# Three of four routed expert blocks get the low part of their hidden values from VectorE instead of GpSimd

**Profiler page.** The page is one execution under the profiler, slowest core; times in us unless marked ns, Lnnn a source line. Parts: engine busy times, 40 slices in busy tenths (PEclk is TensorE's granted clock), DMA queues, the critical chain, the costliest instruction groups (busy, mean ns, idle before and its releaser), DMA issues.

```text
span 1112.0 us, 25062 instructions
## 1 busy us (share of the span) xinstructions
PE 1041.8 (94%) x8112; PEld 492.1 (44%) x8112; DVE 757.8 (68%) x1424; ACT 608.8 (55%) x1085; POOL 598.3 (54%) x657
## 2 busy tenths in 40 slices
PE   5888988988997899999999999999999999999997
PEld 3555555555554333344444444344444444434443
DVE  2467767767677876666666766666676676666665
ACT  4555555555455545555555555555555555555554
POOL 6156456456413455555555555555555555555554
PEclk9999989989899999999999999999999999999999
DMA  4022121121000000000000000000000000000000
GB/s 128 11 65 56 52 62 53 50 62 53 14 3 1 1 1 1 1 1 1 10 0 0 9 0 0 0 9 0 0 9 0 0 0 9 0 0 9 0 0 19
DMA packets 22651, 19.21 MB, mean 17 GB/s; under 512 B 2001, under 2 KB 21457, under 8 KB 22609
## 3 DMA queue, kind: packets, MB, share of 16 engines
q1 hardware_dynamic: 22608, 18.65, 5.9%
HBM read 16.55 MB, written 2.10 MB: 17 GB/s over the span
## 4 chain that ended last, share of the span: by engine, by line
PE 61%; DVE 3%; ACT 2%; POOL 2%; issue 1%; POOLq 0%; DVEq 0%; ACTq 0%
PE ps L1182 21%; PE ps L1184 19%; PE ps L1183 19%; POOL k_st L444 2%; DVE p_s L873 1%; DVE p_s L879 1%; ACT q_st L638 1%; DVE p_s L884 1%; ACT p_s L633 0%; PE ps L1197 0%; PE ps L1209 0%; DVE score L751 0%; ACT L556 0%; DVE rwcat L812 0%; DVE top_b L766 0%
## 5 line engine op out<-in xcount | busy, mean ns | idle before, releaser
L444 POOL TENSOR_TENSOR k_st<-p_s,q_st 128x512 f16<-128x512 f32 x368 | 427.8, 1162 | 350.6 <-ACT q_st L638 264.3
L873 DVE TENSOR_TENSOR p_s<-p_s,ps 128x512 f32<-128x512 f32 x368 | 253.0, 688 | 216.3 <-PE ps L1184 205.7
L633 ACT ACTIVATE p_s<-ps 128x512 f32<-128x512 f32 x368 | 219.6, 597 | 329.8 <-PE ps L1184 329.8
L1182 PE MATMUL ps<-x2t_hi,w_hi 128*128 (+1 forms) x736 | 279.7, 380 | 2.3 <-ACT rwt L562 1.2
L1183 PE MATMUL ps<-x2t_lo,w_hi 128*128 (+1 forms) x736 | 279.7, 380 | 0.0
L1184 PE MATMUL ps<-x2t_hi,w_lo 128*128 (+1 forms) x736 | 279.6, 380 | 0.0
L884 DVE TENSOR_TENSOR p_s<-p_s,ps 128x512 f32<-128x512 f32 x352 | 241.8, 687 | 15.0 <-DVE p_s L873 0.2
L638 ACT ACTIVATE q_st<-p_s 128x512 f16<-128x512 f32 x368 | 228.8, 622 | 7.9 <-DVE p_s L884 7.6
L1182 PE MATMUL ps<-q_st,w_hi 128*128 128x512 f16 x368 | 142.0, 386 | 14.0 <-POOL k_st L444 13.9
L1184 PE MATMUL ps<-q_st,w_lo 128*128 128x512 f16 x368 | 139.6, 379 | 0.0
L1183 PE MATMUL ps<-k_st,w_hi 128*128 128x512 f16 x368 | 139.6, 379 | 0.0
(11 more groups left out here) (129 smaller groups left out, 1054.3 us busy)
## 6 DMA issues: line engine op xcount, KB each, us to landing
w_in<-w_all_dram SPq DMA_DIRECT2D x48, 184.0 KB, 2.3
x_in<-x_dram SPq DMA_DIRECT2D x8, 256.0 KB, 3.1
cnt<-ctx_dram SPq DMA_DIRECT2D x8, 256.0 KB, 2.8
m_in<-mask_dram SPq DMA_DIRECT2D x8, 256.0 KB, 2.9
out_dram<-xn SPq DMA_DIRECT2D x8, 256.0 KB, 2.3
sel_s<-sel_dram SPq DMA_DIRECT2D x1, 512.0 KB, 6.6
onehot_s<-onehot_dram SPq DMA_DIRECT2D x1, 128.0 KB, 6.4
cst<-consts_dram SPq DMA_DIRECT2D x1, 98.0 KB, 3.1
```

The source lines that it names most:

```text
L444: g.tensor_tensor(h_lo[:, k % 2, :], h_f[:, k % 2, :], h_hi[:, k % 2, :], ALU.subtract).then_inc(s_hl, 1)
L633: a.activation(sg[:, k % 2, :], bank(k % 2), ACT.Silu).then_inc(s_sg, 1)
L873: v.tensor_tensor(gu[:, k % 2, :], sg[:, k % 2, :], bank(2 + k % 2), ALU.mult).then_inc(s_gup, 1)
L1182: t.matmul(out, w_hi[:, w_at], a, start=start, stop=False)
```

**Old kernel.**

| | before |
|---|---|
| time, median of 3 runs | 1116.8 us (1116.76 to 1122.95) |
| time of the profiled execution, its span | 1113.78 us, 1112.0 us |
| TensorE busy | 1041.8 us (94%) |
| VectorE busy | 757.8 us (68%) |
| ScalarE busy | 608.8 us (55%) |
| GpSimd busy | 598.3 us (54%) |
| low part on GpSimd (L444), 368 of them | 427.8 us, mean 1162 ns |
| gate times up on VectorE (L873), 368 | 253.0 us, mean 688 ns |
| weighting on VectorE (L884), 352 | 241.8 us, mean 687 ns |
| high part on ScalarE (L638), 368 | 228.8 us, mean 622 ns |
| down's first product (L1182), idle before it | 14.0 us, of it 13.9 until GpSimd's low part |

**Reference program.**

```python
def _mlp(x, gw, uw, dw):
    return jax.nn.silu(x @ gw.T) * (x @ uw.T) @ dw.T
x = hidden_states.reshape(B * S, H)
rw = _route(x, gate_w, gate_bias)                # (tokens, 64), 8 of them not zero
expert_out = jax.vmap(lambda gw_, uw_, dw_: _mlp(x, gw_, uw_, dw_))(Wg, Wu, Wd)
routed = jnp.einsum('eth,te->th', expert_out, rw)
shared = _mlp(x, Sg, Su, Sd)
out = (routed + shared).reshape(B, S, H)
```

**Modification.** GpSimd keeps the low parts of the shared blocks and of the last routed block of each turn of four. VectorE makes the others: that of block n-1 after `gate_up` of block n and ahead of `hidden` of block n. The low parts now have a semaphore for each engine, and whoever waits for a low part waits on the one of the engine that makes it.

```diff
+PL = RS + RR // RU
+VL = RB - PL
...
+        def by_pool(j):
+            return j < RS or (j - RS) % RU == RU - 1
+
+        def wait_low(eng, c, j):
+
+            if j < 0:
+                c, j = c - 1, j + RB
+            if isinstance(c, int) and c < 0:
+                return
+            done = sum(by_pool(i) == by_pool(j) for i in range(j + 1))
+            if by_pool(j):
+                eng.wait_ge(s_hl, c * PL + done)
+            else:
+                eng.wait_ge(s_hlv, c * VL + done)
...
-                    r = turn * RU
-                    for k in range(RU):
-                        low(c * RB + r + (RS + k), k)
+                    low(c * RB + turn * RU + (RS + RU - 1), RU - 1)
...
-            def hidden(n, k, routed):
+            def low(c, j, k):
+                n = c * RB + j
+                wait(dve, s_hh, n + 1)
+                wait(dve, s_d, n - 1)
+                v.tensor_tensor(h_lo[:, k % 2, :], h_f[:, k % 2, :], h_hi[:, k % 2, :], ALU.subtract).then_inc(s_hlv, 1)
+
+            def hidden(n, k, at, routed):
                 wait(dve, s_gup, n + 1)
-                wait(dve, s_hl, n - 1)
+                wait_low(dve, *at)
...
             def block(c, r):
                 gate_up(c * RB + (RS + r), r)
-                hidden(c * RB + (RS + r), r, (c, r))
+                if not by_pool(RS + r - 1):
+                    low(c, RS + r - 1, r + 1)
+                hidden(c * RB + (RS + r), r, (c, r), (c, r))
...
-            def down(n, k, block, start=False, stop=False):
-                wait(pe, s_hl, n + 1)
+            def down(c, j, k, block, start=False, stop=False):
+                wait_low(pe, c, j)
```

More of the change, by code:

```diff
@@ L201, in build @@
         s_sg, s_gup = sem("silu_ready"), sem("gate_times_up")
-        s_h, s_hh, s_hl = sem("hidden_ready"), sem("hidden_high"), sem("hidden_low")
+        s_h, s_hh, s_hl = sem("hidden_ready"), sem("hidden_high"), sem("hidden_low_by_pool")
+        s_hlv = sem("hidden_low_by_vector")
         s_d = sem("down_done")
@@ L449, in _ @@
             deviation2(NC - 1)
-            for k in range(RU):
[L451 to L454, removed]
-                r = turn * RU
-                for k in range(RU):
-                    low(r + (RS + k), k)
+            x2t_low(NC - 1)
+            with pool.Fori(0, RR // RU) as turn:
+                low(turn * RU + (RS + RU - 1), RU - 1)
             with pool.Fori(1, NC) as c:
@@ L898, in shared_blocks @@
                     gate_up(c * RB + k, k)
-                    hidden(c * RB + k, k, None)
+                    hidden(c * RB + k, k, (c, k - RS), None)
             shared_blocks(0)
@@ L1218, in routed @@
                     wait(pe, s_yc, c)
-                down(n + r, r, RR + r if r < RS else r - RS, start=r == 0)
+                down(c, r, r, RR + r if r < RS else r - RS, start=r == 0)
             gate_and_up(0, 0, 0, RR)
@@ L1240, in _ @@
                     gate_and_up(c * RB + k, c, k, RR + k)
-                    down(c * RB + k - 2, k, RR - 2 + k, stop=k == 1)
+                    down(c, k - 2, k, RR - 2 + k, stop=k == 1)
                     if k == 0:
@@ L1248, in _ @@
             for k in range(2):
-                down(NC * RB - 2 + k, k, RR - 2 + k, stop=k == 1)
+                down(NC, k - 2, k, RR - 2 + k, stop=k == 1)
             y_transpose(NC - 1)
```

**Outcome.** The kernel now needs 1.2% more time.

The changed kernel took 1130.6 us (median of 11 runs, 1126.08 to 1142.62) against 1118.8 us of the kernel before on the same chips (11 runs, 1112.13 to 1128.79). The ratio is 1.0115, 95% interval 1.0070 to 1.0159: slower by about 1.2%, or 12 us. The profiled execution took 1127.62 us, its span is 1125.8 us, so the two spans differ by 13.8 us.

A forecast was written before the change was run, and what follows sets the result against it. The prediction took a chain through VectorE, ACT and GpSimd's fourth low part to bound each turn: 8.37 us against 8.09, +25 us on 88 turns, first chunk about 6, together about +25. It forecast 1142 us, range 1120 to 1160.

The forecast's parts named there:

- VectorE has room: Expert stage: VectorE can take the added low parts, 0.60 us each in front of each next weighting.
- The path has not: Expert stage: each weighting waits for the previous low part, then ACT, then the previous weighting; GpSimd's fourth low part starts last.
- The length of the chain: From one block's first product to that of the fourth after it: 8.37 us, or 8.2 with hand-overs of 0.05.
- the hand-over: Waits between engines in the chain, such as weighting to high part: estimated at 0.1 us each.
- The turn before: Four blocks of the expert stage in the kernel before the change: put at 8.09 us.
- The low part at 0.60 us: VectorE's low part in the chain, priced at 0.60 us, the spacing of two independent products there.
- The first chunk: VectorE is back to back there while making the routing; some dozen low parts at 0.60 cost about 6 us.
- The sum: +0.28 us on 88 turns, +25 us, and about 6 us in the first chunk; given as together about +25.
- Slower by over 1%: Outcome case for the whole kernel's time, given a chance of 0.75.
- The strongest way to the other side: Looser chain, three low parts before TensorE asks, blocks near 1.94: 22 us less, some 1097 us; faster by over 1% 0.12.

**Why the prediction was right or wrong.**

The main cause of the measured outcome: once in each turn of four blocks TensorE waits for the low part that is still GpSimd's, and that low part now starts at the end of a chain. VectorE puts a low part ahead of each weighting (the product with the routing weights), so a weighting waits for the low part before it, that one for the high part on ScalarE, and that for the weighting before; two weightings and two low parts of VectorE stand in this way between TensorE's products and GpSimd's low part. One pass of the chain takes 8.19 us in the trace, while a turn of four blocks took 8.02 us before and TensorE's products need 7.76. With GpSimd taken off its end, VectorE making all 44 routed low parts of a chunk, the turn took 7.94 us and the kernel 1114.6 us, 0.994 of the time before, although VectorE had more work still. With only GpSimd's low part of every fourth block cut from 1.15 to 0.31 us the turn fell to 7.77 us and the kernel to 0.983 of the time before; with only VectorE's low parts cut to an eighth of their width the turn fell to 7.94 and the kernel to 0.984.

- "VectorE has room": right. It is busy 79% of the span, and at 85%, with all the low parts, the kernel was faster.
- "The path has not": right, and the trace has the same ten steps in the same order.
- The length of the chain, foretold at 8.37 us a turn: the mechanism was right, the size was not. It measured 8.19. The mis-sized term is the hand-over, put at 0.1 us from VectorE to ScalarE and back, a figure that no row of the kernel before showed; it measured 0.03 to 0.04 (a weighting from 807.14 for 0.68 ends at 807.82, the high part starts at 807.86; a high part ends at 806.50, the low part starts at 806.53). Three of them account for 0.2 us.
- The turn before, put at 8.09 us: too long. That is four thirds of three blocks that hold both late ones (801.35 to 807.42); the fourth takes 1.95 and the turn 8.02 (801.35 to 809.37). So an ordinary turn lost 0.17 us and not 0.28, and the second error hid part of the first. Over a whole chunk the loss is 1.35 us, 0.12 a turn, because the product that TensorE makes in addition in four places of a chunk lengthened some turns before and fits into the wait now.
- The low part at 0.60 us: right. It was taken from two other products of VectorE in a backlog, which follow each other at 0.60, and low part and weighting do the same in the chain (0.60 and 0.61). The record's duration of 0.69 would have been too much. By the Trainium skill, "VectorE: DVE Perf Modes", the section on the TRN2 errata, an fp32 `tensor_tensor` add of N elements takes (N + 151) / 0.96 ns, which for 512 is 691 (an estimate by that page). The low part, float32 less float16 into float16, has 687 ns in the mean in this case's records, close to it; the path is charged less than that.
- The first chunk, foretold at 6 us: about half of it. Between its first down product and that of the second chunk it took 109.4 us before and 112.7 after, 3.2 more, and 109.0 when GpSimd made the low parts of that chunk again. Not every backlog of VectorE there reaches TensorE.
- The sum: 0.28 x 88 is 25 us and the first chunk's 6 come on top, which is 31; "together about 25" counts the 6 not at all. Measured were 12 us by the medians and 13.8 between the two traces (about 3.3 from the first chunk, 9.5 from the seven others, 1.0 at the end of the last). So the forecast of 1142 us had the way and the mechanism right and the size at twice the measured one. "Slower by over 1%" is met by the median ratio, 1.0115, but narrowly: its interval begins at 1.0070.
- The strongest way to the other side, that the low parts come before TensorE asks and blocks run near 1.94 us, did not come about in the changed kernel for the block whose low part is GpSimd's (2.36 us); the other three ran at 1.94 to 1.95. For all four it is what happened when GpSimd's low part was cut short (7.77 us for four). Its price of 0.06 us a block does not follow from 2.02 and 1.94, which give 0.08, but fits the turn of 8.02. The relief of GpSimd was there as well: before, TensorE lost 0.26 us a turn (8.02 - 7.76), and with VectorE's low parts cut short it loses 0.18. Read as a sum of two parts, the change gave 0.08 us a turn and took 0.25.

**What to carry to other kernels.**

Moving work off a busy engine is worth what it takes off the path that the next engine waits for; follow one value through all its hand-overs, over as many blocks as the pattern repeats, and add up. Measure the turn that it replaces over the same number of blocks. A split of three to one made a longer cycle than either whole assignment: with all low parts on the slower GpSimd a turn took 8.02 us, with all the routed ones on VectorE 7.94, with the mix 8.19, because the slowest step stood at the end of the chain that the others had stretched. And price a step of a chain by what follows it: where the next instruction is on the same engine and doesn't need the result, by the spacing of the starts (0.60 us here); where another engine waits for the result, by the recorded duration and the hand-over (0.68 and 0.03).

**What the runs showed of the hardware.**

An operation of VectorE with two inputs in SBUF took longer when it began while GpSimd made a low part. Timeline of the changed kernel in the first chunk:

```profile
381.43 1.16 POOL L462 TENSOR_TENSOR k_st<-p_s,q_st 128x512 f16<-128x512 f32 x1 [8.52 <-ACT q_st L649]
381.78 1.09 DVE L785 TENSOR_TENSOR cmp_a<-gscore 128x256 f32<-128x256 f32 x1
...
382.80 0.41 DVE L786 TENSOR_TENSOR cmp_b<-gscore 128x256 f32<-128x256 f32 x1
```

Two operations of the same shape took 1.09 and 0.41 us; the first began while GpSimd's low part was under way (it ended at 382.59) and ended at 382.87, 0.28 after it. The Trainium skill, "SBUF — State Buffer", section "Who interferes with whom", says that a VectorE instruction with two SBUF inputs contends with a GpSimd instruction that reads SBUF. The same section of the Trainium skill calls the shared port pair an exclusive lock and says that the order of issue decides who blocks. The trace agrees, and so does that of the kernel before: there the instruction of 1.09 us began at 380.98, inside a GpSimd low part that ended at 381.59, and took 0.89 us, to 381.87, again 0.28 after it. In the seventh of its eight executions, with no GpSimd instruction beside it, it took 0.41 (at 334.76 us in the changed kernel). The low parts that VectorE took over have two SBUF inputs too, but never met GpSimd's in the turn shown (GpSimd 808.71 to 809.86, VectorE's next low part at 810.38), and all 264 took between 0.682 and 0.694 us, so this contention is no part of the measured loss through them. What it costs or gives back through the routing in the first chunk was not separated.

The spacing from a gate-up product to the weighting that reads its result took two values, 0.72 us (378.95 after 378.23 in the kernel before) and 0.81 us (808.64 after 807.83 in the changed kernel), with the same recorded durations. What sets it was not tested.
